# An attention kernel with the exponential's scale in a register, the outermost TensorE loop written out, and both maxima products ahead of both exponential products

**Profiler page.** How to read it: one execution, slowest core, us unless ns; L and a number is a source line. 1 busy time by engine, 2 the same in 40 slices (tenths; PEclk the granted TensorE clock), 3 DMA queues, 4 the chain that set the end, 5 groups by cost and what they waited for, 6 DMA issues and landing times. The chain is left out here.

```text
span 3427.7 us, 92631 instructions
## 1 busy us (share of the span) xinstructions
PE 3181.7 (93%) x30630; PEld 1253.7 (37%) x30630; DVE 3042.8 (89%) x3827; ACT 2697.6 (79%) x4854; POOL 491.7 (14%) x741
## 2 busy tenths in 40 slices
PE   4999869999989999999999999999999999997999
PEld 2666532233323322333233223323332333325666
DVE  7998569999989998999899899989998999946887
ACT  1222338999999999999999899999999999992222
POOL 5555320000000000000000000000000000004555
PEclk9999978999999999999999999999999999999999
DMA  2000110000000000000000000000000000000000
GB/s 94 0 0 0 49 58 15 12 17 13 15 16 11 16 13 16 10 16 12 16 10 17 12 15 11 16 16 11 15 13 16 10 16 13 11 5 2 15 15 18
DMA packets 66569, 56.30 MB, mean 16 GB/s; under 512 B 21264, under 2 KB 64016, under 8 KB 66320
## 3 DMA queue, kind: packets, MB, share of 16 engines
q1 hardware_dynamic: 66320, 52.61, 5.1%
HBM read 39.45 MB, written 12.58 MB: 15 GB/s over the span
## 5 line engine op out<-in xcount | busy, mean ns | idle before, releaser
L1088 DVE TENSOR_REDUCE at_maxes<-at_ps_max 128x1 f32<-128x1024 f32 x2048 | 2389.1, 1218 | 170.9 <-PE at_ps_max L915 142.6
L1053 ACT ACTIVATE at_probs<-at_ps_exp,exp_scale 128x512 f32<-128x512 f32 x4096 | 2429.8, 734 | 112.1 <-PE at_ps_exp L924 92.0
L924 PE MATMUL at_ps_exp<-at_q_exp,keys 50*128 50x512 f16 x4096 | 1345.5, 388 | 122.5 <-ACT at_probs L1053 91.1
L944 PE MATMUL at_ps_sum<-at_probs,vh 128*32 128x256 f32 (+1 forms) x15360 | 1290.0, 408 | 0.3 <-ACT at_probs L1053 0.3
L915 PE MATMUL at_ps_max<-keys,at_q_max 48*128 48x512 f16 x4096 | 1222.3, 388 | 34.8 <-DMA at_q_max<-q_parts 18.3
L924 PEld LDWEIGHTS at_ps_exp<-at_q_exp,keys 50*128 50x128 f16 x4096 | 355.1, 93 | 1225.3 <-ACT at_probs L1053 1105.0
L944 PEld LDWEIGHTS at_ps_sum<-at_probs,vh 128*32 128x32 f32 x15360 | 303.0, 108 | 548.5 <-issue 465.8
L882 POOL TENSOR_TENSOR at_scaled<-at_neg,at_unit_part 128x4 f32<-128x4 f32 x128 | 25.7, 201 | 2474.5 <-DVE at_neg L1080 2474.5
L460 PE MATMUL ffn_ps_gu<-w_gu,ffn_x_turned 128*128 128x352 f32 x1024 | 335.3, 471 | 2.8 <-ACT ffn_x_turned L517 2.8
L527 ACT COPY ffn_h_turned<-ffn_ps_h 128x512 f32<-128x512 f32 x64 | 37.6, 587 | 361.6 <-PE ffn_ps_h L480 361.6
L915 PEld LDWEIGHTS at_ps_max<-keys,at_q_max 48*128 48x128 f16 x4096 | 217.8, 94 | 54.4 <-DVE at_maxes L1088 33.6
(11 more groups left out here) (115 smaller groups left out, 1533.1 us busy)
## 6 DMA issues: line engine op xcount, KB each, us to landing
at_q_exp<-at_shift_t SPq DMA_DIRECT2D x1024, 0.5 KB
at_q_max<-q_parts SPq DMA_DIRECT2D x256, 32.0 KB
at_q_exp<-q_parts SPq DMA_DIRECT2D x256, 32.0 KB
x<-in_x SPq DMA_DIRECT2D x4, 1024.0 KB, 11.7
q_parts<-pj_parts SPq DMA_DIRECT2D x16, 256.0 KB, 2.3
k_parts<-pj_parts SPq DMA_DIRECT2D x16, 256.0 KB, 2.4
keys<-k_parts SPq DMA_DIRECT2D x32, 128.0 KB
at_q_max<-q_parts SPq DMA_DIRECT2D x256, 16.0 KB
```

The lines of the kernel that those rows point to most:

```text
L924: pe.matmul(ps_exp[:, place(t) % 3, :], keys[row:row + ROWS + SHIFT, k, t // 2 * P:(t // 2 + 1) * P], q_exp[row:row + ROWS + SHIFT, r, :], ...
L944: mm = pe.matmul(ps_sum[32 * i:32 * i + VW, lo:hi], vh[:, vslot, key_tile(t), :], probs[:, t % 16, lo:hi], start=(q == 0), stop=(q == QUAD ...
L1053: a.activation(probs[:, t % 16, :], ps_exp[:, place(t) % 3, :], ACT.Exp, scale=m.exp_scale[:]).then_inc(s_emptied, 1)
L1088: v.tensor_reduce(maxes[:, slot, p // 4, p % 4:p % 4 + 1], ps_max[:, p % 2, :], AX.X, ALU.max).then_inc(s_reduced, 1)
```

**Timings so far.**

| | before |
|---|---|
| time, median of 3 runs | 3433.88 us (3432.26 to 3434.17) |
| profiled execution: its time, its span | 3429.5 us, 3427.7 us |
| TensorE matmul busy | 3181.7 us (93%) |
| VectorE busy | 3042.8 us (89%) |
| ScalarE busy | 2697.6 us (79%) |
| exponential, 4096 ACTIVATEs | 2429.8 us busy, 734 ns mean of one |
| maxima, 2048 TENSOR_REDUCEs | 2389.1 us busy, 1218 ns mean of one |

**Computes.**

```python
x = x + 0.5 * ffn(layernorm(x))
x = x + attention(layernorm(x))      # 16 heads of 16, all 4096 keys
x = x + 0.5 * ffn(layernorm(x))

# attention, after the projections and the rotary step
att = einsum('bqhd,bkhd->bhqk', q, k) / sqrt(16)
att = softmax(att, axis=-1)
y = einsum('bhqk,bkhd->bqhd', att, v)
return y @ w_o.T
```

**Modification.** The scale of the exponential was a [128, 1] tensor in SBUF; now it is loaded once into a register of ScalarE and each ACTIVATE takes it from there. The outermost TensorE loop over pairs of heads is written out as straight code; the inner loops stay. In each visit the order of the four products was exponential, maxima 1, maxima 0, exponential; it becomes maxima 0, maxima 1, exponential, exponential, with the wait for a free maxima buffer at the head of the visit.

```diff
             def visit(u, t, p, r, k, k_max):
 
-                shifted(u, t, r, k)
                 if k_max is not None:
                     wait(pe, s_reduced, PAIRS * (u + 2) + p - 1)
-                    score(p, 1, r, k_max)
-                    score(p, 0, r, k_max).then_inc(s_scored, 1)
+                    score(p, 0, r, k_max)
+                    score(p, 1, r, k_max).then_inc(s_scored, 1)
+                shifted(u, t, r, k)
                 shifted(u, t + 1, r, k)
...
             head(0, 0, 0)
-            with pe.Fori(0, HEADS // 2 - 1) as half:
+            for half in range(HEADS // 2 - 1):
                 head(2 * half + 1, 1, half)
                 head(2 * half + 2, 0, half + 1)
...
             a.activation(warm[:], m.ident[:, 0:1], ACT.Exp)
+            exp_scale = ctx.enter_context(a.register("at_exp_scale"))
+            a.reg_load(exp_scale, m.exp_scale[0:1, 0:1].bitcast(U32))
...
                     a.activation(probs[:, t % 16, :], ps_exp[:, place(t) % 3, :], ACT.Exp,
-                                 scale=m.exp_scale[:]).then_inc(s_emptied, 1)
+                                 scale=exp_scale).then_inc(s_emptied, 1)
```

**Forecast.** The prediction took ScalarE to bound the kernel: 3434 us, less 140 us for shorter units and 49 us for the six loop returns, gives 3245 us; it predicted 3250 us, range 3210 to 3330.

**Effect.** Faster: a run takes 2.5% less time than it did.

The changed kernel takes 3346.76 us (median of 4 runs, 3346.31 to 3354.52) against 3434.03 us before: ratio 0.9752, 95% interval 0.9735 to 0.9769, or 87 us less. The direction was as forecast; the time lies above the range of 3210 to 3330 us.

What follows compares the result with a forecast made beforehand.

Steps and rivals of the forecast that it cites:

- ScalarE bounds a unit, and the register frees it: ScalarE, nearly never idle, sets the 19.60 us unit; with the scale in a register it stops being the bound.
- an exponential every 0.48 us: On ScalarE, exponentials taking at least 0.58 us would come near a same-shape copy's 0.48 us without the scale tensor.
- ScalarE's 16.5 us in a unit: ScalarE's need per unit after the change: 32 exponentials at 0.485 us plus two copies at 0.48 us.
- The six returns of TensorE's outer loop cost 49 us: Each return of TensorE's outer loop stretches a unit from 19.60 to 27.85 us; straight code saves 49 us.
- Maxima first suits this: In TensorE's visits, maxima products first fill VectorE's next pair once a buffer is free; no separate size given.
- 18.5 us a unit, where VectorE (18.26 us alone) and TensorE meet: New unit time, both engines at 18.3 us with two maxima buffers between: 1.1 us less, 140 us over 127 units.
- half a microsecond for TensorE's turning of the sums: Estimated addition per unit to TensorE's 17.8 us for 16 visits.
- The way to slower: Exponential products behind VectorE's wait reach an unchanged ScalarE late: 0.6 us a unit, 76 us, giving 3461 us; slower 0.03.

**Why the prediction was wrong: the time, though not the direction.**

The main cause of the outcome: the scale in a register makes the kernel 86 us faster, the written-out loop 50 us, and the new order of the products in a visit takes 57 us of that back. Measured alone on the kernel before, the register gave 3343.59 us against 3429.86 and the loop 3380.33; both together with the old order gave 3290.27 us, inside the forecast range of 3210 to 3330 us; with the new order the changed kernel takes 3346.76 us. The three add up to 79 us where 87 were measured, which is within their intervals of some 6 us each. A unit, below, is the work on one head and 512 queries, 16 visits of TensorE; it is timed from one copy of the sums to the next, 127 times in all.

- **ScalarE bounds a unit, and the register frees it: right.** Forecast was an exponential every 0.48 us, as for a copy of the same shape; it is 0.50 us. An exponential that runs alone went from 0.69 us, in the trace before, to 0.60 us:

```profile
999.04 0.69 ACT L1053 ACTIVATE at_probs<-at_ps_exp,exp_scale 128x512 f32<-128x512 f32 x1 [3.30 <-PE at_ps_exp L924]
```

The Trainium skill, "ScalarE: Activation LUTs", section "What ACT_TABLE_LOAD costs", says that each [128,1] pointer operand adds about 93 ns; the 0.09 us here agrees. The forecast counted both copies of a unit at 0.48 us, but the smaller one, 128x68, gives way after 0.19 us; that takes 0.3 us off ScalarE's 16.5 us in a unit, which was not the bound.

- **The six returns of TensorE's outer loop cost 49 us: right.** Alone the written-out loop gave 50 us, and the six units that had been stretched from 19.60 to about 27.4 us took 19.57 to 19.58 us.
- **"Maxima first suits this": wrong, and this step put the time outside the range.** The prediction weighed the order, both maxima products ahead of both exponential products, by VectorE, whose next buffer would be filled sooner. But the same edit puts the two exponential products of a visit back to back. A unit takes 19.36 us with them so, and 18.89 us with maxima products between them: 0.47 us x 124 units = 58 us (the last three units, whose maxima run out, are left aside). Two kernels tell which half of the edit does it. With all four products behind the wait for VectorE but the exponentials kept apart the kernel took 3289.77 us, as with the old order (3290.27 us); with the exponentials back to back and ahead of that wait it took 3368.86 us, more still than the changed kernel, as the maxima then queue behind the held pair and VectorE waits 0.94 us a unit for them instead of 0.70. So it is the neighbourhood of the two, not the wait.
- **How the pair costs.** The trace of the changed kernel shows the two products start together, where the old order has them 0.23 us apart. In alternate visits ScalarE idles 0.15 us before the first of four exponentials, and then the weights of a second exponential product wait 0.16 us until ScalarE gives a buffer back, which stretches the visit from 1.11 to 1.16 us. Five visits of a unit go so, and the one behind the turning of the sums is held for longer and lasts 1.28 us: 5 x 0.05 + 0.17 = 0.42 us of the 0.47 us. That two products issued together ask for two of only three buffers at one moment, while ScalarE needs 1.0 us of a 1.11 us visit to empty two, is the reading of these lines; a fourth buffer was not tried. It fits that with exponentials of half the width the same order ran at 18.46 us a unit: neither the order nor the swap of the two maxima products, which is part of the edit, costs that time when ScalarE is faster.
- **18.5 us a unit, where VectorE (18.26 us alone) and TensorE meet: right as a floor, wrong as a forecast.** With exponentials of half the width a unit took 18.46 us and no idle time of VectorE is listed in it. With full exponentials even the best order stands at 18.89 us. The prediction took TensorE's fastest visits for all sixteen and left 0.2 us for waiting; the waits around ScalarE are 0.90 us a unit in the changed kernel, 0.43 with the old order. (Its estimate of half a microsecond for TensorE's turning of the sums was rather high: the visit with the turning lasts 1.39 us, 0.28 us above the others.) The largest single one was in the trace before: after the copy of the sums TensorE stood idle 0.71 us in every unit until ScalarE gave a buffer back, and a faster exponential left it at 0.67 us with the old order. The trace before, then that with the old order:

```profile
862.57 0.39 PE L924 MATMUL at_ps_exp<-at_q_exp,keys 50*128 50x512 f16 x1 [0.71 <-ACT at_probs L1053]
...
1001.17 0.39 PE L924 MATMUL at_ps_exp<-at_q_exp,keys 50*128 50x512 f16 x1 [0.67 <-ACT at_probs L1055]
```

- **The way to slower, exponentials that reach ScalarE late because they stand behind the wait for VectorE: did not come about.** That wait costs nothing measurable here: 3289.77 us with both exponential products behind it, 3290.27 us with one.

**What to carry to other kernels.**

When one queue feeds several consumers in program order, look at which consumer's buffers consecutive entries ask for: alternate them, and keep two requests on the same short ring apart, above all when its consumer is busy for almost the whole period. In this kernel that was worth 57 us. An engine's best pace in a catching-up stretch is a floor; add the waits that the trace shows once per unit before calling it a forecast. Price each part of a compound edit for itself, as one can hide the loss of another.

**What the runs showed of the hardware that had not been expected.**

- TensorE looks busier when it is held: between 1000 and 1500 us its matmuls are busy 490.28 us in the changed kernel and 481.96 us with the old order, which does more work in that stretch (5724 matmuls against 5591). A pair of which the second product is held covers 0.43 us or more instead of 0.38 and counts as busy, and the idle time that is listed behind the copy of the sums is 0.28 us instead of 0.67.
- Writing the loop out lessened the instruction traffic: the queue for instructions moved 177 packets and 2.90 MB instead of 201 and 3.29 MB, 24 packets less for six returns. Each return had stretched its unit by 7.1 to 8.7 us beyond 19.60; the units at the inner loops' returns were not longer than the others.
- VectorE's reduction of 1024 columns took 1.14 us start to start beside the other engines ((1026.10 - 1012.41)/12) and 1.13 us alone, so what looked like a slower VectorE at 1.154 us was TensorE's pace.
